# First slot halves of both batches ahead of the first gate, second halves between experts, row-tile biases

## The diff under test

Ahead of the first gate stand only the first halves of dispatch and slots of both batches; the second halves of both, and the combine weights, are made between the products of experts 0 to 4, in other banks and buffers. `project_hidden` no longer adds the bias: `add_biases` does, for one expert at a time up to expert 7, and from expert 8 on for two experts with four matmuls on 32 rows each, over a table whose four groups of 32 rows repeat gate, up, gate and up biases. In the attention of batch 1, ScalarE takes one of VectorE's transposed probabilities and its last normalisation; the gate weight of expert 1 is loaded and rounded earlier, and GpSimd splits the weights of experts 0 and 1 in another order. `Wo`, the attended values, one gate buffer and the down outputs lie in a buffer of their own, `spare`. The diff, cut to its core:

```diff
-    bias_rows = sb("bias_rows", [P, 2, F], F32R)
-    pick, pick_f32 = sb("pick", [P, E], F32R), sb("pick_f32", [P, E])
-    minus_rest = sb("minus_rest", [2 * E, 1])
+    bias_rows = sb("bias_rows", [P, F], F32R)
+    pick = sb("pick", [P, E], F32R)
+    minus_rest = sb("minus_rest", [P, 1])
...
-    dispT = cols(shared, 1024 - ST * N, ST, N)
+    dispT_last = sb("dispatch_1_1", [P, 4, N])
+    dispT = [[cols(shared, 1024 - ST * N, 4, N), cols(shared, 1024 - 4 * N, 4, N)],
+             [cols(shared, 1024 - ST * N, 4, N), dispT_last[:]]]
...
-    gate = cols(shared, 0, 2, F)
+    gate = [cols(shared, 0, F), cols(spare, PIECE, F)]
     hid = cols(shared, 1024, 2, F)
-    hT_hi, hT_lo = both((kv_hi, kv_lo), IC * MP, 2, FC, R)
-    eo = cols(kv_plain[:, 0, :], 0, 2, B, D)
+    hT_hi, hT_lo = zip(both((kv_hi, kv_lo), IC * MP, FC, R), both((kv_hi, kv_lo), IC * MP + ES, FC, R))
+    eo = cols(spare, 0, 2, B, D)
...
-             + [("s", 0, u) for u in range(4)] + [("s", 1, 0), ("s", 1, 1), ("c", 0, 0), ("c", 0, 1)]
-             + [("s", 1, 2), ("s", 1, 3), ("c", 1, 0), ("c", 1, 1)])
+             + [("s", b, u) for b in range(B) for u in (0, 1)] + [("c", b, u) for b in range(B) for u in range(2)]
+             + [("s", b, u) for b in range(B) for u in (2, 3)])
+    LATE_BANKS = {("c", 0, 0): 6, ("c", 0, 1): 1, ("c", 1, 0): 6, ("c", 1, 1): 1,
+                  ("s", 0, 2): 1, ("s", 0, 3): 6, ("s", 1, 2): 1, ("s", 1, 3): 2}
     WHOLE_BY_ACT = ([("v", b, t) for b in range(B) for t in (0, 2)] + [("p", b, u) for b in range(B) for u in (0, 2, 4)]
+                    + [("p", 1, 3)]
                     + [("a", b, 0) for b in range(B)] + [("c", b, 0) for b in range(B)])
-    WHOLE_BY_DVE = ([("v", b, 1) for b in range(B)] + [("p", b, u) for b in range(B) for u in (1, 3, 5)]
+    WHOLE_BY_DVE = ([("v", b, 1) for b in range(B)] + [("p", b, 1) for b in range(B)] + [("p", 0, 3)]
+                    + [("p", b, 5) for b in range(B)]
                     + [("a", b, 1) for b in range(B)] + [("c", b, 1) for b in range(B)])
-    TURN_BANKS, LAST_BANKS = (4, 5, 6), (7, 3)
-    X_BANK, SE_BANKS, ATTN_OUT_BANKS, SUMS_BANK = 7, (7, 3), (0, 3), 3
-    CTX_BANKS, LOGIT_BANKS = ((0, 1), (2, 3)), ((7, 0), (1, 2))
-    GATE_UP_BANKS, HIDDEN_BANK, DOWN_BANK, OUT_BANKS = (0, 1), 4, 5, (6, 7)
+    TURN_BANKS = (4, 5, 6)
+    X_BANK, SE_BANKS, ATTN_OUT_BANKS, SUMS_BANK = 7, (7, 3), (0, 3), 6
+    CTX_BANKS, LOGIT_BANKS, SLOT_BANKS = ((0, 1), (2, 3)), ((7, 0), (1, 2)), ((7, 7), (1, 2))
+    GATE_UP_BANKS, HIDDEN_BANK, DOWN_BANK, OUT_BANKS = ((0, 3), (1, 2)), 4, 5, (6, 7)
+    FIRST_PAIR = 8
...
+    def gate_up_bank(e, w):
+        return GATE_UP_BANKS[e % 2 if e >= FIRST_PAIR else 0][w]
...
+        load_piece(1, GATE)
         sp.wait_ge(s_seT, 4)
-        for piece in range(3):
+        for piece in (UP, DOWN):
...
         transpose_logits(0, 0)
-        transpose_logits(0, 1)
         transpose_x2(1)
         keep_clock(LOGIT_BANKS[1][1], 3)
         route_logits(1, 0)
         transpose_dispatch(0, 0)
+        transpose_logits(1, 0)
         route_logits(1, 1)
-        transpose_logits(1, 0)
-        transpose_dispatch(0, 1)
         gather_slots(0, 0)
+        gather_slots(0, 1)
+        transpose_dispatch(1, 0)
+        transpose_logits(0, 1)
         transpose_logits(1, 1)
-        gather_slots(0, 1)
-        gather_slots(0, 2)
-        transpose_dispatch(1, 0)
-        gather_slots(0, 3)
-        keep_clock(LOGIT_BANKS[0][1], 4)
+        pe.wait_ge(s_lg[0], 2)
+        keep_clock(LOGIT_BANKS[0][1], 2)
         gather_slots(1, 0)
         gather_slots(1, 1)
-        keep_clock(LOGIT_BANKS[0][1], 7)
-
-        def project_hidden(e, w):
-
-            if e == 0:
+        keep_clock(LOGIT_BANKS[0][1], 4)
+
+        def add_biases(*experts):
+
+            if experts[0] == 0:
                 pe.wait_ge(*moved("s", 1, 1))
                 pe.wait_ge(s_bias, 1)
-            elif e == E // 2:
+                pe.wait_ge(s_lg[0], 2)
+                pe.wait_ge(s_x2T_in, B)
+                pe.wait_ge(s_acc, B)
+            elif experts[0] == FIRST_PAIR:
+                pe.wait_ge(*moved("s", 1, 3))
+            need(pe, s_gelu, experts[0])
+            need(pe, s_hid, experts[0])
+            for i, (e, w) in enumerate(itertools.product(experts, (GATE, UP))):
+                rows = slice(i * 2 * E, i * 2 * E + 2 * E)
+                pe.matmul(bank(gate_up_bank(e, w)), pick[rows, e:e + 1].to_broadcast([2 * E, R]), bias_rows[rows, :],
+                          start=True, stop=False)
+
+        def project_hidden(e, w):
+
+            if e == E // 2:
                 pe.wait_ge(*moved("s", 1, 3))
             pe.wait_ge(*lower_done(e, w))
-            need(pe, (s_gelu, s_hid)[w], e)
             at = piece_at(e, w)
-            dst = bank(GATE_UP_BANKS[w])
-            pe.matmul(dst, pick[:, e:e + 1].to_broadcast([P, R]), bias_rows[:, w, :], start=True, stop=False)
+            dst = bank(gate_up_bank(e, w))
             product(dst, [
...
         for e in range(E):
-            if e == 3:
-                transpose_sums()
+            if e < FIRST_PAIR:
+                add_biases(e)
+            elif e % 2 == 0:
+                add_biases(e, e + 1)
             project_hidden(e, GATE)
+            if e == 1:
+                transpose_hidden(0)
+            project_hidden(e, UP)
             if e == 0:
-                transpose_dispatch(1, 1)
                 transpose_combine(0, 0)
                 transpose_combine(0, 1)
-                project_hidden(0, UP)
+                transpose_dispatch(0, 1)
+            elif e == 1:
+                transpose_combine(1, 0)
+                transpose_combine(1, 1)
+            elif e == 2:
+                transpose_sums()
+                gather_slots(0, 2)
+            elif e == 3:
+                gather_slots(0, 3)
+                transpose_dispatch(1, 1)
+            elif e == 4:
                 gather_slots(1, 2)
                 gather_slots(1, 3)
-            elif e == 1:
-                transpose_hidden(0)
-                transpose_combine(1, 0)
-                transpose_combine(1, 1)
             if e >= 1:
-                project_hidden(e, UP)
                 down(e - 1)
...
         expert_hi(0, UP)
+        expert_hi(1, GATE)
 
         exps(1, (0, 1, 2, 3))
         move_attended(0, 0)
         exps(1, (4, 5))
         exps(1, (6, 7))
         move_probs(1, 0)
+        last_probs(1)
         move_probs(1, 2)
         expert_hi(0, DOWN)
+        move_probs(1, 3)
         move_probs(1, 4)
+        expert_hi(1, UP)
         move_attended(1, 0)
         x2T_copy(0)
-        expert_hi(1, GATE)
-        expert_hi(1, UP)
+        expert_hi(1, DOWN)
         copy_logits(0)
         copy_logits(1)
+        expert_hi(2, GATE)
 
         x2T_copy(1)
         dispatch_exps(0, 0)
-        dispatch_exps(0, 1)
         dispatch_hi(0, 0)
-        expert_hi(1, DOWN)
-        dispatch_hi(0, 1)
         dispatch_exps(1, 0)
         slots_hi(0, 0)
         slots_hi(0, 1)
         dispatch_hi(1, 0)
-        expert_hi(2, GATE)
-        slots_hi(0, 2)
-        slots_hi(0, 3)
-        dispatch_exps(1, 1)
+        dispatch_exps(0, 1)
         slots_hi(1, 0)
         slots_hi(1, 1)
         combine_exps(0)
+        dispatch_exps(1, 1)
+        combine_exps(1)
+
+        hidden_gate(0)
+        move_combine(0, 0)
+        dispatch_hi(0, 1)
         expert_hi(2, UP)
-        combine_exps(1)
-
-        hidden_gate(0)
-        dispatch_hi(1, 1)
-        move_combine(0, 0)
-        slots_hi(1, 2)
-        slots_hi(1, 3)
-        expert_hi(2, DOWN)
         hidden_gate(1)
         hidden_hi(0)
-        move_combine(1, 0)
         for e in range(1, E):
             if e > 1:
                 hidden_gate(e)
+            if e == 1:
+                move_combine(1, 0)
             if e + 2 < E:
                 expert_hi(e + 2, GATE)
-            if 2 <= e < E - 1:
+            if e < E - 1:
                 expert_hi(e + 1, DOWN)
             move_output(e - 1)
             hidden_hi(e)
-            if e == 3:
+            if e == 2:
                 move_sums()
+                slots_hi(0, 2)
+            elif e == 3:
+                slots_hi(0, 3)
+                dispatch_hi(1, 1)
+            elif e == 4:
+                slots_hi(1, 2)
+                slots_hi(1, 3)
...
+        def make_picks():
+
+            dve.wait_ge(s_ident, 2)
+            dve.tensor_reduce(pick[:], ident[:].rearrange("p (t e) -> p e t", e=E), AX.X, ALU.max).then_inc(s_pick, 1)
+            dve.tensor_reduce(minus_rest[:], ident[:].rearrange("p (t j e) -> p t j e", j=2, e=E)[:, :, 1, :], AX.XY,
+                              ALU.add, negate=True).then_inc(s_pick, 1)
...
         pair_inv(1, 3)
-        last_probs(1)
         move_probs(1, 1)
         residual(0)
-        move_probs(1, 3)
         move_probs(1, 5)
         routing_input(0)
         move_attended(1, 1)
...
         residual(1)
         routing_input(1)
```

(133 more changed lines are left out.)

59 lines of the change are left out of this document (21 added, 38 removed).

## The computation

```python
x = x + attention(layernorm(x), ctx_1024)          # 8 heads of 64, 375 keys, out @ Wo + bo
x2 = layernorm(x)                                  # then, inside the ffn, layernorm * norm_g + norm_b
se = layernorm(slot_embeds, slot_g, slot_b) * scale
logits = einsum("bnd,esd->bnes", x2, se)           # 112 tokens x 1024 slots per batch
dispatch = softmax(logits, axis=1)                 # over tokens
combine = softmax(logits.reshape(b, n, -1), -1)    # over all slots
slots = einsum("bnd,bnes->besd", x2, dispatch)
gate = gelu(slots @ Wg + bg);  up = slots @ Wu + bu
eout = (gate * up) @ Wd + bd
x = x + einsum("bns,bso->bno", combine, eout)
```

## The kernel as it stood

| | us |
|---|---|
| device time, median of 3 runs | 189.59 (189.44 to 200.3) |
| the profiled execution's own time | 188.46 |
| its span, slowest core (all cores 184.5 to 186.9) | 186.9 |
| PE busy | 168.2 (90%) |
| DVE / ACT / POOL busy | 128.5 / 117.1 / 93.4 |

### Profiler output for the unedited kernel

How to read it: one execution, slowest core, us unless ns; L and a number is a source line. 1 busy time by engine, 2 the same in 40 slices (tenths; PEclk the granted TensorE clock), 3 DMA queues, 4 the chain that set the end, 5 groups by cost and what they waited for, 6 DMA issues and landing times.

```text
span 186.9 us, 3638 instructions; the slowest of 8 cores (184.5 to 186.9 us)
## 1 busy us (share of the span) xinstructions
PE 168.2 (90%) x1000; PEld 138.2 (74%) x1000; DVE 128.5 (69%) x210; ACT 117.1 (63%) x223; POOL 93.4 (50%) x92
## 2 busy tenths in 40 slices
PE   5897989998859967897899999999999999999972
PEld 5897857886748533564778888888888888888851
DVE  0396999547792437779759898937878687895322
ACT  3236327969721536789695888748688786866320
POOL 5092971508992364543350555655646666466200
PEclk9999999999996999999999999999999999999998
DMA  4898692008409972123305538999499899800001
GB/s 107 215 299 251 107 278 79 2 4 218 122 11 259 294 217 81 52 102 112 111 1 146 195 78 277 305 291 338 132 292 282 240 294 280 319 31 4 2 0 49
DMA packets 21607, 30.27 MB, mean 162 GB/s; under 512 B 1786, under 2 KB 12314, under 8 KB 21588
## 3 DMA queue, kind: packets, MB, share of 16 engines
q1 hardware_dynamic: 21300, 29.51, 52.9%
q10 hardware_dynamic: 288, 0.52, 0.9%
HBM read 29.80 MB, written 0.23 MB: 161 GB/s over the span
## 4 chain that ended last, share of the span: by engine, by line
PE 68%; DVE 9%; issue 8%; POOL 5%; ACT 5%; DMA 3%; DVEq 0%; SPq 0%; ACTq 0%; POOLq 0%
PE banks L398 14%; PE banks L400 14%; PE banks L399 14%; PE banks L674 4%; PE banks L686 4%; PE banks L723 3%; DMA shared<-in_ctx 3%; POOL weights_lo L1371 3%; PE banks L531 2%; DVE shared L1165 2%; POOL weights_raw L1416 2%; PE banks L517 2%; ACT weights_hi L759 2%; PE banks L484 2%; PE banks L458 1%
## 5 line engine op out<-in xcount | busy, mean ns | idle before, releaser
L1371 POOL TENSOR_TENSOR weights_lo<-weights_raw,weights_hi 128x512 fp32r<-128x512 f32 x44 | 65.3, 1505 | 61.0 <-ACT weights_hi L759 61.0
L759 ACT ACTIVATE weights_hi<-weights_raw 128x1024 fp32r<-128x1024 f32 x50 | 51.3, 1053 | 3.6 <-PE banks L542 1.9
L1000 DVE TENSOR_TENSOR weights_lo<-weights_raw,weights_hi 128x1024 fp32r<-128x1024 f32 (+1 forms) x27 | 37.6, 1393 | 3.3 <-ACT weights_hi L759 3.3
L1000 DVE TENSOR_TENSOR keys_values_lo<-banks,keys_values_hi 128x512 fp32r<-128x512 f32 (+2 forms) x28 | 18.0, 649 | 14.4 <-ACT keys_values_hi L759 14.3
L400 PE MATMUL banks<-weights_hi,slots_lo 128*128 128x512 f32 x64 | 25.2, 393 | 0.0
L399 PE MATMUL banks<-weights_lo,slots_hi 128*128 128x512 f32 x64 | 25.1, 393 | 0.0
L398 PE MATMUL banks<-weights_hi,slots_hi 128*128 128x512 f32 x64 | 25.1, 391 | 0.0
L759 ACT ACTIVATE keys_values_hi<-banks 128x512 fp32r<-128x512 f32 (+2 forms) x28 | 15.7, 566 | 13.7 <-PE banks L686 4.8
L759 ACT ACTIVATE logits<-banks 64x256 f32<-64x256 f32 (+2 forms) x20 | 8.4, 421 | 21.5 <-PE banks L400 18.0
L398 PE MATMUL banks<-weights_hi,keys_values_hi 128*128 128x256 f32 x64 | 18.2, 284 | 1.0 <-DVE keys_values_lo L1000 1.0
L400 PE MATMUL banks<-weights_hi,keys_values_lo 128*128 128x256 f32 x64 | 18.0, 281 | 0.0
(11 more groups left out here) (168 smaller groups left out, 341.8 us busy)
## 6 DMA issues: line engine op xcount, KB each, us to landing
weights_raw<-in_L_ffn_Wg SPq DMA_DIRECT2D x16, 512.0 KB, 7.7
weights_raw<-in_L_ffn_Wu SPq DMA_DIRECT2D x16, 512.0 KB, 8.6
weights_raw<-in_L_ffn_Wd SPq DMA_DIRECT2D x16, 512.0 KB, 7.1
weights_raw<-in_L_ffn_slot_embeds SPq DMA_DIRECT2D x1, 1024.0 KB, 7.8
weights_raw<-in_L_xattn_Wk ACTq DMA_DIRECT2D x2, 256.0 KB, 5.5
weights_raw<-in_L_xattn_Wq SPq DMA_DIRECT2D x1, 512.0 KB, 3.8
weights_raw<-in_L_xattn_Wv SPq DMA_DIRECT2D x1, 512.0 KB, 5.2
weights_whole<-in_L_xattn_Wo SPq DMA_DIRECT2D x1, 512.0 KB, 9.9
```

The lines of the kernel that those rows point to most:

```text
L759: return act.activation(dst, src, ACT.Copy, **kw)
L1000: return dve.tensor_tensor(dst, src, raw(hi), ALU.subtract)
L1371: done = pool.tensor_tensor(w_lo[:, at, part], wraw[:, at, part], raw(w_hi[:, at, part]), ALU.subtract)
```

## Expected

The prediction took a four-engine relay to bound the kernel before the first gate and TensorE after it. Terms of -3.7, +1.4, +0.3, +0.4 and -1.8 summed to -3.4, giving 186.2 us, range 183.8 to 189.2.

## On the chip

New time over old: 1.031, so slower.

The kernel became slower: 195.43 us, the median of four runs (193.87 to 196.79), beside 189.63 before; the ratio is 1.031, 95% interval 1.022 to 1.040. The prediction was 186.2 us, between 183.8 and 189.2. Medians are over all executions; the ratios leave out those in which a part of the chip ran slower.

What follows compares the result with a forecast made beforehand.

Steps and rivals of the forecast that it cites:

- What bounds the kernel: Before the first gate a relay of short steps between four engines; from it on TensorE, a 512-column matmul every 0.23 us.
- The steps up to the first exponentials come 2.1 us sooner: Batch 1's shorter attention wait and earlier reciprocal deviation together bring the first exponentials about 2.1 us forward.
- The first gate moves from 86.45 to 82.8: Earlier exponentials, and 1.6 us from second-half slots and normalisation put behind the gate, start it 3.7 us sooner.
- into an idle stretch: Before the first gate, GpSimd's 2.68 us low half of a weight, rounded early, is split while GpSimd is idle.
- +1.4 for six gathers: Behind the first gate, six gather matmuls come in at 0.23 us each, adding 1.4 us.
- +0.3 and +0.4 for waits: Expert 1's bias waiting for expert 0's product adds 0.3 us; ScalarE and VectorE crowding in experts 0 to 4, 0.4.
- Row tiles save 1.8 us: Four biases on overlapping 32-row tiles save 0.35 to 0.7 us in each of four expert pairs, 1.8 us in all.
- The sentence for the slower side: Second-half work holds experts 1 to 4 back about 1 us each, row tiles do not overlap: 191.0 us; slower, chance 0.06.

## Afterwards

### Why the prediction was wrong

**The main cause.** The change lets GpSimd make eight low-half subtractions in one stretch, 9.81 us from 64.28 on, just when VectorE has to multiply the first dispatch by its inverse sums. That multiply has two SBUF operands. It took 7.61 us where 0.63 is its time beside an idle GpSimd, and it ended 0.48 us after GpSimd's run. ScalarE, TensorE and all that leads to the first gate wait for it. With a single wait added that holds GpSimd until the first multiply is done, the changed kernel takes 189.34 us instead of 195.43 (0.993 times the kernel before instead of 1.031); held until the second one, 188.33. With a run of four subtractions the multiply took 2.74 us. With a run of six, put into the kernel before and nothing else of the change, it took 5.68 us, and that kernel went from 190.18 to 194.41. The gate's delay adds up on the slowest core: 88.78 less 6.98 for the multiply, 1.73 for the routing products and 0.45 for the transposes behind it, both slowed by the lower clock, is 79.6, and with GpSimd held for both multiplies the gate came at 79.8 to 81.1.

The Trainium skill, "SBUF — State Buffer", section "Who interferes with whom", says that a VectorE instruction with two SBUF inputs contends with a GpSimd instruction that reads SBUF; the traces agree, with 7.61 us against 0.63. Its section "SBUF: two separate sides" has whichever starts first hold the shared pair for its whole instruction. By that alone the multiply would have waited for the subtraction in progress, 1.23 us at most. Here it waited for that one and the five behind it, and the measurement decides.

**Point by point.**

- *What bounds the kernel*: right. Before the gate a relay of short steps sets the time, behind it TensorE, with no wait of 0.8 us or more from expert 2 on until the last expert.
- *The steps up to the first exponentials come 2.1 us sooner*: right, and a little small. The reciprocal deviation of batch 1 no longer waits for a subtraction (61.45 instead of 66.64), and the attention product of batch 1 starts at 53.81 instead of 56.07, in two parts, and waits 0.39 us for VectorE instead of 1.53. The exponentials start 2.4 to 3.3 us sooner on the six cores that were at full clock from 40 to 65 us before. On the slowest core, and one more, it is 4.5 us, of which 1.5 is the attention product at a granted clock of 0.66 before (4.03 us instead of 2.52).
- *The first gate moves from 86.45 to 82.8*: this is the step that failed. The gate came at 88.78. The prediction moved GpSimd's subtractions "into an idle stretch" and priced only what left VectorE's queue. The stretch that they filled was idle for GpSimd, but not for the interface that it shares. The sign was there in the timeline of the kernel before, where the same multiply took 1.58 us with a subtraction beside it and 0.63 without:

```profile
69.71 2.49 POOL L1371 TENSOR_TENSOR weights_lo<-weights_raw,weights_hi 128x512 fp32r<-128x512 f32 x2
...
71.11 1.58 DVE L1165 TENSOR_TENSOR shared<-shared,disp_inv 128x448 f32<-128x448 f32 x1
...
73.54 0.63 DVE L1165 TENSOR_TENSOR shared<-shared,disp_inv 128x448 f32<-128x448 f32 x1
```

  With GpSimd held for both multiplies the gate came at 79.8 to 81.1, in the mean of the cores 5.0 us sooner than before where 3.7 were forecast. So what the prediction took out of the relay was there; what it left out was the price of the run.
- *No term for the clock*: missed. While TensorE waited for the multiply, its granted clock fell to the lower level (0.50 from 70 to 75 us), and the routing products behind it took 3.61 us instead of 1.88. The change also took five dummy matmuls away and left 1.88 us idle ahead of the gate. Behind that the clock fell again on seven of the eight cores, and on the slowest one expert 0's biases and twelve products took 4.9 us up to the combine transposes, where a core at full clock took 3.3 (0.43 + 0.34 + 11 x 0.23). That is 3.3 us in all on this core, the first half of it a consequence of the multiply. With GpSimd held and ten more dummies no core fell from 80 to 85 us, and the kernel took 186.08 us; that the clock at the gate alone makes the 2.2 us below 188.33 is not shown, since the two were measured at different times, and the slower one had a lower clock in the experts too. Beside a kernel measured with it, which has neither the ten dummies nor pairs of experts and took 189.47 us, they are worth an estimated 1.0 us: 3.4 in all less 2.4 for four pairs.
- *Behind the gate, +1.4 for six gathers and +0.3 and +0.4 for waits*: about right in sum. From the first bias to expert 5's hidden transposes the changed kernel took 3.8 us longer: 1.4 for the gathers, 1.6 for the clock, and most of the rest for the biases. Expert 1's bias waited 1.0 us, not 0.3, for expert 0's hidden product, but a wait of 0.95 us that the kernel before had behind expert 0's gate product is gone.
- *Row tiles save 1.8 us*: mis-sized. Four biases on four tiles cost as much as two on two, 0.43 us up to the next product, so the tiles do overlap; a pair of experts took 10.73 us against 11.06 before, 0.33 less where the forecast had 0.45, and 1.3 for four. But experts 1 to 7, whose two biases also went to 32-row tiles, each became 0.15 us longer (5.23 against 5.08 from expert 5's hidden transposes to expert 6's), 1.0 us in all: the first bias starts 0.53 us after the transposes instead of 0.36, and the product after the biases takes 0.34 instead of 0.23. The net was -0.3. With every bias on 32-row tiles for one expert at a time, two experts took 11.33 us, so such tiles without pairs cost more than they save. The Trainium skill, "TensorEngine Tiling (Array Packing)", section "Theoretical Speedup", gives up to 4x for a small dimension of at most 32. Here four biases took 0.43 us against 4 x 0.23 = 0.92, 2.1 times as fast, and of these 0.49 us a pair kept 0.33.
- *The sentence for the slower side* named experts 1 to 4 held back by the second halves. They were not: the one wait of TensorE there is expert 1's 1.0 us for expert 0's hidden product.

So the rearranged halves do pay: the gate comes 5 us sooner once GpSimd is held. With only that wait added, more than half of it is spent behind the gate, on gathers, clock and tiles, and the kernel ends 1.0% (0.3 to 1.6) below the one before, and 2.1% (1.2 to 3.0) with the dummies. What stood ahead was one multiply that met one run.

### What to carry to other kernels

Work moved into an engine's idle time is not free when another engine shares its way to memory. Before moving GpSimd work, list VectorE's instructions with two SBUF operands on the critical path and look in the trace for the same instruction with two durations; where there are two, hold GpSimd's long run with one wait until the urgent one is done. When dummies that keep TensorE busy are taken away, count the idle time left ahead of the next long product.

### What the runs showed of the hardware

- A VectorE multiply with two SBUF operands was shut out for what was left of a run of GpSimd subtractions, not for one of them: 7.61, 5.68, 2.74 and 2.79 us long, each ending 0.48 or 0.49 us after the run's end. At other times it came in between two of them: in 0.88 or 0.89 us on all eight cores when GpSimd was held for the first multiply alone (GpSimd's run grew from 9.81 to 10.31 us), in 1.57 us on one core of eight when it was held for both, and in 1.70 us in the kernel before, behind the first gate (a run of two grew from 2.5 to 2.90 us). What lets it in was not found.
- VectorE's subtractions with one operand in PSUM were not touched: 0.69 us for 112x512 beside a busy GpSimd and beside an idle one.
- The granted clock also sank, to 0.81 over 10 us at the lowest, with TensorE fully busy in the experts. It did so on every core of the two kernels that held GpSimd (with all pairs and the dummies of the change), on six cores of the one with a run of four, and on four of the kernel before with a run of six. These four kernels were measured together. The traces of the kernels before and after, of the one with more dummies and of the one without pairs had 1.00 there. No cause was tested.
